# Order of the work at the turn of an attention step in a four-FFN, two-attention kernel

### What does this kernel compute?

```python
x = x + 0.5 * _L0_ffn_ref(_layernorm(x), ...)      # 9 gated FFNs of width 128, top 2 of 8 weighted
x = x + _L0_attn_ref(_layernorm(x), ...)           # causal, 16 heads of 8, linear bias
x = x + 0.5 * _L0_ffn_ref(_layernorm(x), ...)
x = x + 0.5 * _L1_ffn_ref(_layernorm(x), ...)      # top 1 of 8 experts of width 512
x = x + _L1_attn_ref(_layernorm(x), ...)           # window of 64, 16 heads of 8
x = x + 0.5 * _L1_ffn_ref(_layernorm(x), ...)

att = softmax(q @ k.T / sqrt(8) + mask, axis=-1)   # per sequence and head
y = (att @ v).transpose(0, 2, 1, 3).reshape(B, T, C)
return y @ W_proj + b_proj
```

### What does the change do?

VectorE normalises the rows of `nn` at the head of a step, ahead of the division of `prev`. TensorE turns the divided attention of `prev` behind the projection of `nxt`'s values, into PSUM bank 7 in place of bank 4, and ScalarE copies it out behind the copy of the values; the first weighted product of the next sequence then waits for that copy (`atS`) and no longer for the division (`at`). In the first step of each attention, where there is a `nxt` and no `now`, TensorE gets one 128 x 512 bf16 product that nobody reads (`heat(1, 3)`) in every round but the first. In the last step that has a `nxt` the first ranks of the next phase's routing come a round later, and the turning of its second chunk of rows moves behind the rounds.

```diff
 # ScalarE, step
-                        if prev:
-                            act.wait_ge(s["atT"], prev[0] + 1)
-                            if nn:
-                                act.wait_ge(s["tr"], nn[0] + 1)
-                            act.activation(attT[:], PS[:, 4, 0:2 * P]...).then_inc(s["atS"], 1)
                         if nxt:
...
+                        if prev:
+                            act.wait_ge(s["atT"], prev[0] + 1)
+                            act.activation(attT[:], PS[:, 7, 0:2 * P]...).then_inc(s["atS"], 1)
...
+                        if nxt:
+                            exponentials(*nxt, 0)
                         if is_last(nxt) and now and n in feeds:
                             turned_rows_kept(feeds[n], 1)
                         if nxt:
-                            exponentials(*nxt, 0)
                             exponentials(*nxt, 1)
 # VectorE, step
+                        if nn:
+                            normalised(*nn)
                         if prev:
...
-                        if nn:
-                            normalised(*nn)
                         if nxt:
                             blend(*nxt, 2)
 # TensorE, weighted
-                                pe.wait_ge(s["at"], i * 2)
+                                pe.wait_ge(s["atS"], i)
 # TensorE, step
-                        if prev:
-                            i, _ = prev
-                            pe.wait_ge(s["at"], (i + 1) * 2)
-                            if now:
-                                pe.wait_ge(s["qm"], (i + 2) * 2)
-                            for t in range(2):
-                                ins = pe.transpose(PS[:, 4, t * P:(t + 1) * P], att[:, t, :], ident[:])
...
                             ins.then_inc(s["v"], 1)
+                        if prev:
+                            i, _ = prev
+                            pe.wait_ge(s["at"], (i + 1) * 2)
+                            for t in range(2):
+                                ins = pe.transpose(PS[:, 7, t * P:(t + 1) * P], att[:, t, :], ident[:])
...
                         for r in range(NR):
                             unread = 0
+                            if r and nxt and not now:
+                                heat(1, 3)
...
-                                if r == 5:
+                                if r == 6:
                                     rank(into, 0)
-                                if r == 7:
-                                    turn_normalised(into, 1)
...
                             turn_maxima(nxt[0], 1)
+                            if is_last(nxt) and now and n in feeds:
+                                turn_normalised(feeds[n], 1)
```

More of the change, by code:

```diff
@@ L871, in step @@
                                 exponentials(*now, 2 + r)
-                        if prev:
-                            act.wait_ge(s["atT"], prev[0] + 1)
-                            if nn:
-                                act.wait_ge(s["tr"], nn[0] + 1)
-                            act.activation(attT[:], PS[:, 4, 0:2 * P].rearrange("p (t c) -> p t c", t=2),
-                                           ACT.Copy).then_inc(s["atS"], 1)
                         if nxt:
@@ L887, in step @@
                                            ACT.Copy).then_inc(s["vs"], 1)
+                        if prev:
+                            act.wait_ge(s["atT"], prev[0] + 1)
+                            act.activation(attT[:], PS[:, 7, 0:2 * P].rearrange("p (t c) -> p t c", t=2),
+                                           ACT.Copy).then_inc(s["atS"], 1)
                         if nn:
@@ L1846, in step @@
                                 heat(OPENING[r], 6)
-                        if prev:
-                            i, _ = prev
-                            pe.wait_ge(s["at"], (i + 1) * 2)
-                            if now:
-                                pe.wait_ge(s["qm"], (i + 2) * 2)
-                            for t in range(2):
-                                ins = pe.transpose(PS[:, 4, t * P:(t + 1) * P], att[:, t, :], ident[:])
-                            ins.then_inc(s["atT"], 1)
-                            if is_last(prev) and n in feeds:
-                                heat(HEAT["projection"], 2)
                         if nn:
@@ L1876, in step @@
                             ins.then_inc(s["v"], 1)
+                        if prev:
[3 more added lines that the diff above has]
+                                ins = pe.transpose(PS[:, 7, t * P:(t + 1) * P], att[:, t, :], ident[:])
+                            ins.then_inc(s["atT"], 1)
+                            if is_last(prev) and n in feeds:
+                                heat(HEAT["projection"], 2)
                         for r in range(NR):
                             unread = 0
+                            if r and nxt and not now:
+                                heat(1, 3)
                             if now and not nxt:
```

### Where does the old version spend its time?

How to read it: one execution, slowest core, us unless ns; L and a number is a source line. 1 busy time by engine, 2 the same in 40 slices (tenths; PEclk the granted TensorE clock), 3 DMA queues, 4 the chain that set the end, 5 groups by cost and what they waited for, 6 DMA issues and landing times.

```text
span 814.1 us, 21239 instructions
## 1 busy us (share of the span) xinstructions
PE 733.9 (90%) x8015; PEld 557.0 (68%) x8033; DVE 534.4 (66%) x1559; ACT 396.3 (49%) x738; POOL 404.6 (50%) x377
## 2 busy tenths in 40 slices
PE   3998988999999998989996999589999998889994
PEld 2887875666666656878773888457777776647884
DVE  5878875788777766688873455376666675734441
ACT  4455422777777765435420444146665653404441
POOL 2532431566666776553554133225555556752554
PEclk9999998899999999999999899899999998998998
DMA  7311780000000002200002111100000000021331
GB/s 273 104 31 48 290 282 1 1 2 2 3 2 2 2 2 78 80 27 27 14 21 81 30 48 47 72 2 3 3 4 2 3 3 2 22 88 34 43 43 9
DMA packets 20228, 37.24 MB, mean 46 GB/s; under 512 B 5033, under 2 KB 15026, under 8 KB 19618
## 3 DMA queue, kind: packets, MB, share of 16 engines
q1 hardware_dynamic: 14464, 29.44, 11.1%
q0 software_dynamic: 5072, 4.68, 2.8%
q10 hardware_dynamic: 594, 1.78, 0.6%
HBM read 30.16 MB, written 14.63 MB: 55 GB/s over the span
## 4 chain that ended last, share of the span: by engine, by line
PE 59%; DVE 17%; issue 9%; POOL 6%; DMA 3%; ACT 3%; SPq 1%; POOLq 0%; DVEq 0%; ACTq 0%
PE PS L1709 6%; PE PS L1608 5%; PE PS L2032 4%; PE PS L1507 4%; PE PS L1508 4%; PE PS L1509 4%; PE PS L1716 3%; PE PS L2013 3%; PE PS L2015 3%; PE PS L2014 3%; PE PS L1739 2%; PE PS L1802 2%; PE PS L2023 2%; PE PS L1745 2%; DVE mtmp L1292 2%
## 5 line engine op out<-in xcount | busy, mean ns | idle before, releaser
L661 POOL TENSOR_TENSOR big<-stage,big 128x512 f16<-128x512 f32 x160 | 183.8, 1165 | 101.9 <-ACT stage L863 101.2
L859 ACT ACTIVATE big<-PS 128x512 f16<-128x512 f32 x160 | 95.8, 598 | 45.0 <-PE PS L1768 33.3
L1292 DVE TENSOR_REDUCE mpad<-PS 128x4 f16<-128x512 f32 x96 | 66.8, 697 | 54.1 <-PE PS L1745 44.0
L863 ACT ACTIVATE stage<-PS 128x512 f32<-128x512 f32 x160 | 96.2, 601 | 4.5 <-POOL big L661 4.3
L1709 PE MATMUL PS<-masksb,identb 128*128 128x512 bf16 x256 | 89.5, 391 | 4.1 <-DVE mpad L1292 1.1
L1608 PE MATMUL PS<-w,big 128*128 128x128 f32 x576 | 79.3, 281 | 12.3 <-DVE big L1183 12.2
L1608 PEld LDWEIGHTS PS<-w,big 128*128 128x128 f32 x576 | 71.4, 191 | 22.3 <-DVE big L1183 16.0
L1149 DVE SCALAR_TENSOR_TENSOR residual<-PS,cw,residual 128x128 f32<-128x128 f32 x288 | 80.5, 342 | 4.5 <-PE PS L1608 4.5
L806 ACT ACTIVATE big<-PS,b 128x512 f32<-128x512 f32 x72 | 49.3, 684 | 66.5 <-PE PS L1509 64.0
L500 POOL TENSOR_TENSOR rstd<-ve,halfpow 128x4 f32<-128x4 f32 (+1 forms) x32 | 28.7, 896 | 94.3 <-DVE ve L1262 56.1
L1183 DVE SCALAR_TENSOR_TENSOR big<-PS,b,big 128x512 f32<-128x512 f32 x72 | 53.8, 748 | 31.6 <-ACT big L806 31.2
(11 more groups left out here) (265 smaller groups left out, 1931.0 us busy)
## 6 DMA issues: line engine op xcount, KB each, us to landing
xs_dram<-in_c_zero SPq DMA_DIRECT2D x8, 1032.0 KB, 20.4
stage<-in_w SPq DMA_DIRECT2D x8, 512.0 KB, 3.7
last_row<-in_w_last SPq DMA_DIRECT2D x8, 512.0 KB, 3.7
q<-xs_dram SPq DMA_DIRECT2D x46, 64.5 KB, 1.8
v<-in_w SPq DMA_DIRECT2D x1, 2048.0 KB, 8.0
big<-in_wqk SPq DMA_DIRECT2D x2, 512.0 KB, 5.2
out_x<-residual SPq DMA_DIRECT2D x1, 1024.0 KB, 3.9
stage<-in_w ACTq DMA_DIRECT2D x1, 896.0 KB, 7.9
```

Of the source, the lines that this page charges most:

```text
L661: pool.tensor_tensor(prob16[1][:, at_r, :, :], prob[:, r % 2, :, :], prob16[0][:, at_r, :, :], ALU.subtract).then_inc(s["pl"], 1)
L859: act.activation(prob16[0][:, (NR * par + r) % 8, :, :], sc, ACT.Exp)
L863: act.activation(prob[:, r % 2, :, :], sc, ACT.Exp).then_inc(s["pf"], 1)
L1292: dve.tensor_reduce(dst, PS[:, r % 2, :].rearrange("p (g k) -> p g k", g=G), AX.X, ALU.max, negate=True).then_inc(s["mx"], 1)
```

### How long did it take before?

| | |
|---|---|
| time, median of 3 | 823.86 us (822.17 to 824.02) |
| profiled execution: own time | 816.05 us |
| profiled execution: span | 814.1 us |
| granted TensorE clock, mean | 0.967 |
| TensorE busy | 733.9 us (90%) |
| VectorE busy | 534.4 us (66%) |
| ScalarE busy | 396.3 us (49%) |
| GpSimd busy | 404.6 us (50%) |
| chain that ended last | TensorE 59%, VectorE 17%, issue 9%, GpSimd 6%, DMA 3%, ScalarE 3% |

### Faster or slower?

Slower: a run takes 0.64% more time than it did.

The changed kernel took 825.84 us (median of 42 runs, 822.16 to 834.3) beside 823.92 us for the kernel before (42 runs, 813.05 to 836.23). The ratio, from which disturbed runs are left out, is 1.0064, with a 95% interval of 1.0046 to 1.0082: about 5.3 us slower (0.0064 x 823.92; 3.8 to 6.8 us). The profiled execution took 826.87 us, with a span of 825.1 us. That is close to its median, while the profiled execution of before (816.05 us) lay 8 us under its own; so the difference of the two spans, 11.0 us, overstates the change.

A forecast was written before the change was run, and what follows sets the result against it. At step turns VectorE runs without a gap and TensorE waits for it. A0 +1.5 us, A1 +7.5 us and unread products -2 us made +7 us, cut to +4 us: 827.5 us, range 818.5 to 835.

The forecast's parts named there:

- the meeting with GpSimd: A1 step turns: normalising and the division's last add land on GpSimd's subtractions, 1.2 us a step, all of it showing.
- moving the turning (transposing) of the normalised rows: Step turns, five per attention: TensorE's wait (0.68 us in A0) is moved, not removed; the projection still needs VectorE's blend.
- The attention turned behind the projection: Step turns: turning the divided attention, 0.28 us formerly inside idle time, now follows the projection, about 0.3 us a step.
- normalising was to cost 0.2 us more: A0 step turns: normalising about 0.2 us dearer, division's last add gets about that back; five steps cost +1.5 us.
- the way to 820 us: A1: the clock holds and normalising slips between GpSimd's subtractions, giving 820 us; chance of faster by over 0.3%: 0.27.
- The unread products: A0's first step: if they hold TensorE's clock, some 3 us come back; two thirds counted, -2 us.
- The shifted ranks: Next phase's routing ranks, coming a round later: counted as nothing.
- cut to +4 us: Whole sum: +7 us lowered to +4 us because the meeting with GpSimd in A1 was inferred.

### Why was the prediction right?

The prediction was 827.5 us and slower, in a range of 818.5 to 835 us; measured were 825.84 us and a ratio of 1.0064 (1.0046 to 1.0082).

Below, A0 and A1 are the first and the second attention. A step is the time from one projection of the values to the next in the pipeline of eight sequences; five steps of each attention have both a sequence to divide and one to normalise.

**The main cause.** In A1, normalising the rows ahead of the division moved it onto GpSimd's subtractions. The two normalising instructions together grew from 0.60 to 1.22 us and the last add of the division from 0.39 to 0.94 us, each ending 0.2 to 0.3 us after a GpSimd subtraction; TensorE's projection of the values waited 1.45 us for the blend behind them. A full step of A1 rose from 19.84 to 21.21 us. With normalising alone put back behind the division it took 20.06 us, and the whole kernel 0.9976 of the time of before. With GpSimd's subtraction cut from 512 to 64 columns (the rest of it left out), and the new order kept, normalising took 0.60 us, the add 0.39 us and the step 20.07 us. So it is the meeting with GpSimd that costs, and not the order as such. The Trainium skill, page "SBUF — State Buffer", section "Who interferes with whom", says that VectorE, in a mode that uses both its ports or with two inputs in SBUF, and GpSimd share one pair of ports, and that the one that starts second waits for the end of the first; the trace agrees, with the ends 0.2 to 0.3 us apart. The add has two inputs in SBUF; whether normalising ran in the mode with both ports no trace here shows.

**The sum, term by term.**
- That moving the turning (transposing) of the normalised rows only moves TensorE's idle time was right: in A0 the waits of 0.68 us ahead of the turning and 0.22 us ahead of the projection became one of 1.24 us ahead of the projection, since the blend still stands behind division and normalising together.
- The attention turned behind the projection was put at 0.3 us a step. With normalising back in its old place it was 0.22 us in A1 and 0.27 us in A0, and turning it ahead again gave back 0.2 to 0.27 us.
- For A0, normalising was to cost 0.2 us more and the add to give as much back, so that five steps would cost 1.5 us. Normalising took 0.31 us more and the add 0.39 us less, together about 0.1 us gained, so most later steps rose by 0.17 us; all steps behind the first made +0.8 us.
- For A1, 1.2 us a step for the meeting with GpSimd and 0.3 us for the turning were forecast, +7.5 us in five steps. It was 1.15 and 0.22 us, but the five steps made +5.6 us: the first of them rose by 1.1 us, and in one the kernel before had the meeting already (normalising 1.48 us, the step 20.85 us, and the same step 21.07 us with normalising put back), which the forecast had not seen. That normalising might slip between the subtractions, the way to 820 us, came true in none of the five.
- The unread products were put at 3 us, counted at two thirds. They gave 2.83 us in A0's first step (21.88 to 19.05 us), and without them the step took 21.91 us, most of it at a granted clock of 0.50. Left out of the sum was that they cost time where the clock holds anyway: A1's first step rose from 14.30 to 15.16 us, and was 15.15 to 15.16 us with normalising or the turning put back too. Both together give the -2 us that were counted, by luck.
- The shifted ranks were counted as nothing; no run tests them alone. The stretch behind the last projection of A1 took 143.5 us before and 143.0 us after.

The forecast's terms gave +7 us before they were cut to +4 us for doubt about GpSimd; the steps at full clock give about +4.6 us (-2 in A0, +6.7 in A1), and the ratio about +5.3 us (3.8 to 6.8). The mechanism and its price in A1 were right. The cut rested on no row, and that it came near what the terms had too much is luck. (823.86 and 4 us make 827.9 us, and not quite the 827.5 us that was given.)

**What the forecast did not have.** In the profile after, the clock fell to its lower level (1.2 GHz) in three of the ten turns of a step where TensorE had just stood idle for 1.24 to 1.45 us in one piece, and such a step took 1.6 to 2.5 us longer. Without the unread products the same idle stretches were followed by a fall in one turn of ten; with the attention turned ahead again (0.95 to 1.16 us idle in one piece) in one of ten; with normalising put back (1.04 us in A0) in three of A0's five. In the profile before, with 0.62 to 0.68 us in one piece, the clock fell in no turn that had such a wait. So the falls are not bound to the new place of normalising, and what they take of the 5.3 us in the timed runs stays open. The mean granted clock of the timed runs speaks against a large share: on the chip of the experiments its median was 0.962 for the kernel before, 0.969 and 0.973 for the two variants that keep the products, with normalising or the turning put back, and 0.956 for the one without them.

### What carries over to other kernels?

Moving an instruction ahead on an engine without idle time did not shorten the chain behind it here; it changed what the instruction met. Before VectorE work between SBUF tiles is moved, lay GpSimd's timeline beside the new place: the same two instructions took 0.60 us beside an idle GpSimd and 1.82 us beside a busy one. Look at the margin too: in one step of five of the kernel before, the two began 0.25 us ahead of a subtraction in place of 0.37 us and took 1.48 us in place of 0.60 us. A short product that fills TensorE's idle time is worth its time only where the clock would fall without it: it gave 2.8 us in one first step and cost 0.9 us in the other, against an execution in which the clock had held there.

### What was not expected of the hardware?

GpSimd does not keep VectorE out for a whole run of back-to-back instructions. In the first attention (A0) after the change, the two normalising instructions that began 0.55 us into two back-to-back subtractions took 0.70 and 1.20 us: each ended just behind one subtraction, and the second subtraction got in between. VectorE, then GpSimd:

```profile
213.13 0.70 DVE L1268 TENSOR_SCALAR xn<-residual,mv,rstd 128x127 f32<-128x127 f32 x1
213.75 1.20 DVE L1268 TENSOR_SCALAR xn<-residual,mv,rstd 128x127 f32<-128x127 f32 x1
...
212.58 1.16 POOL L661 TENSOR_TENSOR big<-stage,big 128x512 f16<-128x512 f32 x1 [3.41 <-ACT stage L863]
213.69 1.17 POOL L661 TENSOR_TENSOR big<-stage,big 128x512 f16<-128x512 f32 x1
```

The clock in the first step of the second attention (A1) differed between two executions without unread products: it held in the profile before (14.30 us) and fell in the run of the changed kernel that left them out (18.81 us). With them it held in all four executions (15.15 to 15.16 us).
